# A one-core macaron block on Trainium2: packed constants, split parameter load, new step orders

## The edit

Four loads on ACT's queue (identity, expert indices, weights, tables) become one, `consts`, of 840 bytes per partition, with the indices kept as bit patterns. The load of batch 1 comes right behind it. The parameter load on SP's queue is split: norm weights and learning-rate bias ahead of `wqkv`, scale and offset behind it. The mask load moves from ahead of FFN weights 1 to behind FFN weights 2. The halving of `scl` moves from step R to the first P2 of DVE. All four step lists have new orders; of each, the beginning is shown, and further on single steps change places. The first steps of PE are now G1 P1 P2 C F where they were G1 C F P1 P2.

```diff
-NPAR = 6 * D + FD + 3 * NH
+NEARLY = 2 * D + FD + 3 * NH
+NPAR = NEARLY + 4 * D
+NCONST = P + 48 + 2 + E + 4 * TOPK
...
     "pe": """
-        G1 C F P1 P2 F F D P4 F F F D F PR D S F P3 D P1 S P2 T D S F Ta V S T D F V D P4 D F T PR D D V S
+        G1 P1 P2 C F F P4 F D D F F F PR F D P3 D S P1 F P2 S D Ta F T S D V F P4 T D V S D D PR F T D S V
...
     "act": """
-        G1 CX P1 F P2 Q F F F F F P4 N F PR F P3 P1 S S P2 T F Ta V Q N T E F V P4 S T PR F V S S T Tc1 G1 V
+        P1 G1 P2 F F CX Q F N F F P4 PR F F P3 P1 F P2 S Ta F Q T S V F T E S P4 V PR N F S T V Tc1 G1 S Tc2
...
     "dve": """
-        G G1 G C L L P1 R F P1 P2 F F F F N F F N2 F S F S G1 Z S P2 F Ta F K S N F S Tb FE N2 L Tc1 P1 Tc2 S
+        G G G1 L L P1 P1 C R P2 F F F F N N2 F F F F S S Z P2 F Ta S F S K N G1 F S Tb N2 FE Tc1 L L Tc2 P1
...
     "pool": """
-        R G G L F L P2 Q F F NR F F N F F F P2 Q F NR F Ta F N L Tc2 F P2 Q NR Ta F F L N Tc2 F F F P2 Q F
+        R G L L P2 F F Q NR N F F F F G F P2 F Q F NR F Ta F N L Tc2 F L P2 Q F NR Ta F N Tc2 F F P2 F Q F
...
             sp.dma_start(wff[:, 0:2, :], wff_d[:, 0:2, :]).then_inc(l_wff[0], 16)
+            sp.dma_start(par[:, 0:NEARLY], par_d[0:NEARLY].partition_broadcast(P)).then_inc(l_norm, 16)
             sp.dma_start(wqkv[:], wqkv_d).then_inc(l_wqkv, 16)
-            sp.dma_start(par[:], par_d.partition_broadcast(P)).then_inc(l_par, 16)
-            sp.dma_start(mask[:], mask_d).then_inc(l_mask, 16)
+            sp.dma_start(par[:, NEARLY:], par_d[NEARLY:].partition_broadcast(P)).then_inc(l_par, 16)
...
                 if i == 2:
+                    sp.dma_start(mask[:], mask_d).then_inc(l_mask, 16)
                     sp.dma_start(wo[:], wo_d).then_inc(l_wo, 16)
...
-            act.dma_start(ident[:], ident_d).then_inc(l_ident, 16)
-            act.dma_start(idx_i[:], idx_d).then_inc(l_route, 16)
-            act.dma_start(topw[:], topw_d).then_inc(l_route, 16)
-            act.dma_start(small[:], small_d).then_inc(l_small, 16)
+            act.dma_start(consts[:], consts_d).then_inc(l_consts, 16)
             act.dma_start(xs[:, 1], x_d[1].rearrange("(t p) d -> p t d", p=P)).then_inc(l_x[1], 16)
...
                 elif kind == "R":
-                    dve.wait_ge(l_par, 16)
-                    dve.wait_ge(l_small, 16)
+                    dve.wait_ge(l_norm, 16)
+                    dve.wait_ge(l_consts, 16)
                     link(dve.tensor_scalar(qknw[:, 0:D], qknw[:, 0:D], -HD ** -0.5, None, ALU.mult))
-                    link(dve.tensor_scalar(scl, scl, 0.5, None, ALU.mult))
...
                 elif kind == "P2":
                     (b, t), s = ORDER[n], n % 2
+                    if n == 0:
+                        dve.wait_ge(l_par, 16)
+                        dve.tensor_scalar(scl, scl, 0.5, None, ALU.mult)
                     dve.wait_ge(th_ready, n + 1)
-                    dve.wait_ge(l_par, 16)
```

More of the change, by code:

```diff
@@ L83 @@
-        Tc1 G1 D F Tc2 V S P3 T F P1 S V P2 O1 S T F O2 Ta S V F T O3 D V D P4 T F PR V D S F Tb T S V Tc1 T
-        D D P3 Tc2 S F O1 Ta S V O2 D O3 T F V T Tb F V Tc1 T F Tc2 D V F O1 D D O2 D O3 D""",
-    "act": """
-        G1 CX P1 F P2 Q F F F F F P4 N F PR F P3 P1 S S P2 T F Ta V Q N T E F V P4 S T PR F V S S T Tc1 G1 V
[L87 to L91, removed]
@@ L92 @@
-    "dve": """
[L93 to L98, removed]
+        G1 P1 P2 C F F P4 F D D F F F PR F D P3 D S P1 F P2 S D Ta F T S D V F P4 T D V S D D PR F T D S V
@@ new lines @@
+        Tb D Tc1 T G1 P3 Tc2 F V P1 S T P2 O1 S V O2 F T O3 Ta V D F D P4 T S F PR V Tb F T Tc1 P3 S V Tc2 F
+        P1 S P2 O1 D F T S Ta D O2 V D D F O3 T S F V P4 D D PR F Tb T F Tc1 D V Tc2 T S P3 V D O1 D S O2 O3
+        P1 T P2 G1 S Ta P4 V F T S V F T Tb V F T Tc1 PR F S P3 V Tc2 P1 F S O1 P2 T O2 S Ta V D D D O3 F D
+        D T S F Tb V T P4 Tc1 V F Tc2 PR T F P3 S P1 V P2 O1 S F Ta D D O2 S O3 T F V D T D D Tb V S G1 P4
+        Tc1 T PR F Tc2 D V S T P3 F P1 V S P2 O1 S T F O2 S V O3 Ta P4 D T F D V D T PR F V S F Tb S T Tc1 F
@@ new lines @@
+        Tc2 V S T P3 F O1 V Ta D S T O2 D D D V O3 T Tb F V Tc1 T F V Tc2 F O1 D D O2 D O3 D""",
+    "act": """
+        P1 G1 P2 F F CX Q F N F F P4 PR F F P3 P1 F P2 S Ta F Q T S V F T E S P4 V PR N F S T V Tc1 G1 S Tc2
+        P3 T V F P1 S P2 V O2 F Q S Ta F V P4 N F V S PR F Tc1 V Tc2 P3 F P1 S P2 E F T Ta Q O2 N S F V T S
+        V P4 F F PR F T Tc1 S V Tc2 T P3 V S O2 P1 P2 Ta G1 T P4 V S F T S V N Q F T V S F T Tc1 PR F P3 Tc2
+        V S P1 F S P2 E Ta V O2 S F F Q V Tc1 P4 N S F V PR Tc2 P3 P1 V F S P2 F Ta S O2 V Q N F S V P4 G1
+        Tc1 PR F S Tc2 V P3 F P1 S S V P2 T O2 S F V Ta E Q P4 T F V T PR F V N S F S T Tc1 S F Tc2 V P3 F S
+        Ta V O2 V S F V Tc1 F Tc2 V F O2""",
@@ new lines @@
+    "dve": """
+        G G G1 L L P1 P1 C R P2 F F F F N N2 F F F F S S Z P2 F Ta S F S K N G1 F S Tb N2 FE Tc1 L L Tc2 P1
+        Tc3 S F T O1 S P2 T O3 F Ta F T N S F Tb N2 P1 T Tc1 F Tc2 S Tc3 F O1 Z S P2 F Ta S F O3 K F N S F
+        Tb Tc1 N2 Tc2 F S Tc3 O1 FE L O3 P1 L L G P1 G1 S S P2 Ta F N S F Tb F Tc1 N2 F S Tc2 Tc3 S O1 F T Z
+        S Ta K F P2 T S Tb O3 T F Tc1 N L P1 F N2 Tc2 T Tc3 S F O1 S P2 F Ta O3 T S G T F G1 Tb S N Tc1 T F
+        N2 P1 Tc2 T S FE Tc3 S F O1 Z S P2 O3 F Ta F S K F S N F Tb S Tc1 N2 F Tc2 S T Tc3 O1 Ta T S F T Tb
+        F T Tc1 F Tc2 O3 Tc3 O1 F O3 FE""",
@@ L99 @@
     "pool": """
-        R G G L F L P2 Q F F NR F F N F F F P2 Q F NR F Ta F N L Tc2 F P2 Q NR Ta F F L N Tc2 F F F P2 Q F
-        NR Ta F N F F F Tc2 L L G Q P2 Ta F NR N L F F Tc2 P2 F F Ta Q F NR N Tc2 F F F P2 Q F NR Ta G N F L
-        Tc2 F F P2 Q F NR Ta F F N F Tc2 Ta F F F F Tc2 F""",
+        R G L L P2 F F Q NR N F F F F G F P2 F Q F NR F Ta F N L Tc2 F L P2 Q F NR Ta F N Tc2 F F P2 F Q F
+        NR F Ta N F F Tc2 F L L L G Q P2 Ta F NR F N Tc2 F F F P2 Ta Q F NR N Tc2 L F F F P2 Q F Ta G NR F N
@@ L103 @@
+        Tc2 F F P2 Q F NR Ta F F F N Tc2 F Ta F F F Tc2 F""",
 }
@@ L132, with build @@
 SCHEDULE = {engine: number(engine, kinds) for engine, kinds in STEPS.items()}
-def build(nc, x_d, wff_d, wqkv_d, wo_d, w02_d, w1_d, idx_d, topw_d, par_d, ident_d, mask_d, small_d, out_d):
+def build(nc, x_d, wff_d, wqkv_d, wo_d, w02_d, w1_d, par_d, consts_d, mask_d, out_d):
     ctx = ExitStack()
@@ L151, in build @@
         par = sb("par", [P, NPAR])
-        ident = sb("ident", [P, P])
-        small = sb("small", [P, 48 + 2 + E])
+        consts = sb("consts", [P, NCONST])
+        ident, small = consts[:, 0:P], consts[:, P:P + 48 + 2 + E]
+        topw = consts[:, NCONST - 4 * TOPK:NCONST - 2 * TOPK]
+        idx_i = consts[:, NCONST - 2 * TOPK:NCONST].bitcast(I32)
         mask = sb("mask", [P, 4 * P])
@@ L166, in build @@
         xs = sb("xs", [P, B, 2, D])
-        idx_i = sb("idx_i", [P, 2, TOPK], I32)
-        topw = sb("topw", [P, 2, TOPK])
         coef1 = sb("coef1", [P, 2, TOPK, E])
@@ L255, in build @@
         keep_prev, keep_cur = mask[:, 2 * P:3 * P], mask[:, 3 * P:4 * P]
-        qknw, scl, off = par[:, 0:512], par[:, 512:1024], par[:, 1024:1536]
-        ttw_w, lrb = par[:, 1536:1536 + FD], par[:, 1536 + FD:NPAR]
+        qknw, ttw_w, lrb = par[:, 0:512], par[:, 512:512 + FD], par[:, 512 + FD:NEARLY]
+        scl, off = par[:, NEARLY:NEARLY + 512], par[:, NEARLY + 512:NPAR]
         l_x = [sem(f"l_x{b}") for b in range(B)]
-        l_route, l_par, l_small, l_ident, l_mask = (sem(n) for n in ("l_route", "l_par", "l_small", "l_ident", "l_mask"))
+        l_consts, l_norm, l_par, l_mask = (sem(n) for n in ("l_consts", "l_norm", "l_par", "l_mask"))
         l_wqkv, l_wo, l_init = (sem(n) for n in ("l_wqkv", "l_wo", "l_init"))
@@ L264, in build @@
         stored = sem("stored")
-        zeroed, consts, trig_ready = sem("zeroed"), sem("consts"), sem("trig_ready")
+        zeroed, ones_ready, trig_ready = sem("zeroed"), sem("ones_ready"), sem("trig_ready")
         coef_ready, coefx_psum, coefx_ready = (sem(n) for n in ("coef_ready", "coefx_psum", "coefx_ready"))
@@ L373, in _ @@
                     pool.memset(w1ho[:], 0.0).then_inc(zeroed, 1)
-                    pool.memset(vS[:, :, :, :, HD:2 * HD], 1.0).then_inc(consts, 1)
+                    pool.memset(vS[:, :, :, :, HD:2 * HD], 1.0).then_inc(ones_ready, 1)
                 elif kind == "L":
@@ L588, in _ @@
                 if kind == "C":
-                    dve.wait_ge(l_route, 32)
-                    dve.wait_ge(l_small, 16)
+                    dve.wait_ge(l_consts, 16)
                     pick = coef1[:].rearrange("p t k e -> p (t k) e")
                     link(dve.tensor_tensor(pick, expert_no.unsqueeze(1).broadcast_to([P, 2 * TOPK, E]),
-                                           spread(idx_i[:].rearrange("p t k -> p (t k)"), 2 * TOPK, E), ALU.is_equal))
-                    link(dve.tensor_tensor(pick, pick, spread(topw[:].rearrange("p t k -> p (t k)"), 2 * TOPK, E), ALU.mult))
```

(39 more changed lines are left out.)

## What the kernel has to compute

```python
x = x + 0.5 * ffn(layernorm(x))      # batch 0 only: sum over 4 chosen experts of w * (silu(x Wg) * (x Wu)) Wd
x = x + attn(layernorm(x))           # all four batches
x = x + 0.5 * ffn(layernorm(x))

# attn, per batch: qkv = h @ Wqkv.T
#   softmax attention: rmsnorm(q), rmsnorm(k), rope, 16 heads, window 128
#   fast weights, in chunks of 128 tokens: silu(q), silu(k) * scale + offset, normalised; silu(v);
#     learning rates softplus(h @ lr_w.T + lr_b + c); update w0, w1, w2, read them with q
#   out = (attention + rmsnorm(fast)) @ Wo.T
```

## Baseline

| what | value |
|---|---|
| time, median of 3 runs (range) | 279.69 us (278.29 to 283.09) |
| profiled execution: its own time / its span | 279.31 us / 277.5 us |
| PE busy | 256.9 us (93%) |
| DVE, POOL, ACT busy | 210.6, 145.0, 134.1 us (76%, 52%, 48%) |
| PE in the chain that ended last | 77% |
| gate and up matmuls into GU (L836) | 81.8 us in 640 records |
| HBM read, written | 12.22 MB, 1.05 MB |
| DMA rate in the first five slices of 6.9 us | 269, 396, 334, 409, 355 GB/s |

### Profiler output for the unedited kernel

The page is one execution under the profiler, slowest core; times in us unless marked ns, Lnnn a source line. Parts: engine busy times, 40 slices in busy tenths (PEclk is TensorE's granted clock), DMA queues, the critical chain, the costliest instruction groups (busy, mean ns, idle before and its releaser), DMA issues.

```text
span 277.5 us, 6774 instructions
## 1 busy us (share of the span) xinstructions
PE 256.9 (93%) x2474; PEld 212.0 (76%) x2474; DVE 210.6 (76%) x631; ACT 134.1 (48%) x406; POOL 145.0 (52%) x206
## 2 busy tenths in 40 slices
PE   0299999999999999999879999999999999999996
PEld 0279878878687978887559878886878788788794
DVE  2184566998988857876686799988979788699953
ACT  1025457564654367354384662357535386643320
POOL 7018925863289238543279512975792356721431
PEclk9999999999999999999999999999999999999999
DMA  7999800000000000000000000000000000000001
GB/s 269 396 334 409 355 2 4 0 4 0 2 22 0 2 0 4 20 2 0 2 0 2 2 2 0 22 0 2 4 0 2 1 2 19 4 2 0 15 8 57
DMA packets 6224, 13.69 MB, mean 49 GB/s; under 512 B 2096, under 2 KB 4272, under 8 KB 6192
## 3 DMA queue, kind: packets, MB, share of 16 engines
q1 hardware_dynamic: 5344, 12.90, 12.3%
q10 hardware_dynamic: 848, 0.37, 0.5%
HBM read 12.22 MB, written 1.05 MB: 48 GB/s over the span
## 4 chain that ended last, share of the span: by engine, by line
PE 77%; DVE 11%; DMA 3%; ACT 3%; issue 3%; POOL 2%; ACTq 1%; DVEq 0%; POOLq 0%
PE GU L836 24%; PE DN L847 10%; PE XY L869 5%; PE PT L942 4%; PE PT L930 4%; PE SC L919 4%; PE SC L912 3%; DMA small<-small_dram 3%; PE XY L1013 3%; PE XY L871 3%; PE SC L836 3%; PE XY L997 2%; PE TR L966 2%; PE XY L983 2%; PE XY L1019 1%
## 5 line engine op out<-in xcount | busy, mean ns | idle before, releaser
L836 PE MATMUL GU<-fxT,wff 128*128 128x128 f32 x640 | 81.8, 282 | 0.9 <-DVE fb L645 0.7
L836 PEld LDWEIGHTS GU<-fxT,wff 128*128 128x128 f32 x640 | 76.4, 195 | 5.4 <-DVE fb L645 2.3
L396 POOL TENSOR_TENSOR fh<-fb,coefx 128x256 f32<-128x256 f32 x44 | 32.7, 751 | 45.0 <-DVE fb L645 34.9
L847 PE MATMUL DN<-wff,fh 128*128 128x256 f32 x176 | 44.0, 384 | 0.0
L476 ACT ACTIVATE fth<-GU 128x256 f32<-128x256 f32 x40 | 15.4, 385 | 39.7 <-PE GU L836 39.6
L847 PEld LDWEIGHTS DN<-wff,fh 128*128 128x128 f32 x176 | 31.2, 190 | 4.2 <-issue 1.1
L644 DVE SCALAR_TENSOR_TENSOR fb<-fth,GU 128x256 f32<-128x256 f32 x40 | 16.7, 417 | 6.4 <-ACT fth L476 5.4
L546 ACT ACTIVATE pS<-SC,nmax 128x128 f32<-128x128 f32 x64 | 18.3, 372 | 6.2 <-DVE nmax L723 6.2
L546 ACT ACTIVATE pS<-pS,nmax 128x128 f32<-128x128 f32 x64 | 20.2, 394 | 1.3 <-DVE nmax L713 1.2
L930 PE MATMUL PT<-ident,pS 128*128 128x128 f32 x128 | 19.7, 277 | 0.6 <-ACT oS L560 0.5
L645 DVE TENSOR_TENSOR fb<-fb,GU 128x256 f32<-128x256 f32 x40 | 16.8, 421 | 1.4
(11 more groups left out here) (152 smaller groups left out, 541.7 us busy)
## 6 DMA issues: line engine op xcount, KB each, us to landing
wff<-wff_dram SPq DMA_DIRECT2D x11, 768.0 KB, 10.2
out<-xs SPq DMA_DIRECT2D x8, 128.0 KB, 1.8
par<-par_dram SPq DMA_DIRECT2D x1, 806.0 KB, 8.4
wqkv<-wqkv_dram SPq DMA_DIRECT2D x1, 780.0 KB, 6.1
xs<-x_dram SPq DMA_DIRECT2D x3, 256.0 KB, 12.6
mask<-mask_dram SPq DMA_DIRECT2D x1, 256.0 KB, 8.9
xs<-x_dram ACTq DMA_DIRECT2D x1, 256.0 KB, 11.4
wo<-wo_dram SPq DMA_DIRECT2D x1, 256.0 KB, 12.4
```

The costliest lines, as they stand in the source:

```text
L396: pool.tensor_tensor(heads(fh[:, m % 3], 2, P), heads(fb[:, m % 2], 2, P), coefx[:, t * P:(t + 1) * P].unsqueeze(1).broadcast_to([P, 2, P] ...
L836: mm = pe.matmul(gate_up(m)[:, (2 * g + a) * P:(2 * g + a + 1) * P], wff[:, 2 * i + a, (2 * g + k) * P:(2 * g + k + 1) * P], fxT[:, t, k * ...
L847: mm = pe.matmul(DN[:, 0:D], fh[:, m % 3, a * P:(a + 1) * P], wff[:, 2 * i + a, 2 * D:3 * D], start=(i == 0 and a == 0), stop=(i == NU - 1 ...
```

## Timing with the edit

Change in run time: +0.94%.

| | before | after |
|---|---|---|
| time, median (range), 20 runs each | 279.68 us (278.29 to 283.17) | 282.43 us (282.03 to 282.99) |
| profiled execution's span | 277.5 us | 280.8 us |
| PE busy | 256.9 us | 259.0 us |
| PE idle in the span | 20.6 us | 21.8 us |

The ratio is 1.0094, with a 95% interval of 1.0078 to 1.011: the change makes the kernel slower by 0.9%, some 2.7 us. The ratio is one of fast executions alone, and so not the quotient of the two medians. Idle time in the table is span less busy time.

A forecast was written before the change was run, and what follows sets the result against it. PE, busy 93% of the span, was taken to bound the kernel, with its reachable idle time at the start. The sum was 279.7 - 2.6 + 0.2 = 277.3 us; predicted 277.2 us, range 273.8 to 280.2.

The forecast's parts named there:

- reordered steps behind the head: Steps after the start of the lists, in their new order: counted as zero, with 2 us of doubt either way.
- The coefficients stop bounding the start: Start of PE's work: packed load lands near 4 us, so routing coefficients, begun only at 10.89 us before, bound nothing.
- PE then waits for xs of batch 1: Start of PE's work: xs lands at about 7.6 us, not 14.08; the projection runs at 10.7 us; 2.6 us gained.
- The slow first matmuls stay: Start of PE's work: the projection, instead of FFN unit 0, pays for slow first matmuls, some tenths more (0.2 us).
- The parameter and mask loads bring nothing: Moved or split loads of parameters and mask: they have slack, so no gain.
- On the other side: Strongest opposing case: xs near 10 us, no PE gain, added DVE and POOL waits, about 282 us; no separate chance given.

## Review

### Why the prediction was wrong

Forecast were 277.2 us (the terms of the sum give 277.3) and no slower end than 280.2; measured were 282.43 us. The main cause is the reordered steps behind the head, which the sum put at nothing: with the new loads and the new head in place they took the kernel from 278.85 to 282.43 us, 3.6 us more.

- *The coefficients stop bounding the start, as the packed load lands near 4 us.* Right: it landed at 3.9 us (issue at 0.72 plus 3.2).
- *PE then waits for xs of batch 1, there at about 7.6 us, so that the projection starts at 10.7 us.* The mechanism was right, the size was not. It landed at 9.52 us and the projection started at 12.80. The three loads less on ACT's queue, with SP's loads changed beside them, brought it forward by 4.6 us, not by 6.5: it still took 8.3 us from its issue. In the eight other kernels that were profiled with these loads it took 6.8 to 8.0 us, which is 8.0 us at the earliest. The Trainium skill, "DMA: Bandwidth & Descriptors", section "Issuing engines are not separate DMA queues", says that loads issued from different engines end up on the same 16 DMA engines and interleave; the 8.3 us for these 256 KB, while SP's large loads were under way, are in line with it, though no run here took those away. PE's restart gained 0.65 us (12.29 to 11.64) instead of 2.6.
- *The slow first matmuls stay, and the projection pays some tenths more.* Right in kind, and the sign of the size was wrong: four of the projection's matmuls took 3.17 us instead of 1.98, and the first FFN unit 1.95 instead of 3.62, so this cost 0.5 us less than before and not 0.2 more. After two FFN units PE was 1.1 us ahead.
- *The reordered steps behind the head count as zero, with 2 us of doubt either way.* This is the step that failed. With the new loads, the new head and the old orders behind it, which is what the sum describes, the kernel took 278.85 us, 1.6 over the sum and inside the range. On that head the new orders behind it cost 3.6 us (278.85 to 282.43), more than the doubt allowed. On the old head they cost 3.7 (277.58 to 281.27), but there a wait of 2.2 us, where the old head meets the new lists, is part of it. With the new loads the new head costs another 1.2 to 1.3 us against the old one, on which PE restarted with the coefficients at 8.13 us; in the profiles 0.7 us of it arise at the head and the rest is a slow FFN unit near 144 us.
- *The parameter and mask loads bring nothing.* Not tried alone. All changes of the loads together bring 1.9 us with the old orders and 5.7 with the new ones.
- *On the other side, xs lands near 10 us, PE gains nothing, the new orders add waits on DVE and POOL, and the time is about 282 us.* The time came out so, and two of its reasons with it: xs was there at 9.52 us, and the new orders cost 3.6. But PE did gain 1.1 us at the head, and that the cost of the orders is waits on DVE and POOL was not shown. The prediction had named this way and ended its range 1.8 us short of it.

Where in the lists the 3.6 us arise is settled in part. Laid beside the kernel with the same loads and head and the old orders behind them, after falls back by 1.3 us between 32 and 134 us, by nothing in sum from there to 218 us, and by 1.3 us from there to the end; each profile has one slow FFN unit in the middle stretch. Kernels that take the old orders up to some point agree in direction: with them up to 130 us the time was 280.57 us, up to 205 us 280.68, and to the end 278.85. Their steps of 1.9, 0.1 and 1.8 us hold a slow unit in one profile and a wait of their own making in another, so they are no prices. The two places that looked worst in the trace were not the cause. Moving back the step for which PE stood 1.5 us at 140.9 us gave 282.12 us: the wait passed on to the next step, unshortened. Bringing forward also DVE's late addition into xs (180.6 us, before at 176.1) gave 282.01 us. Which steps lose the time was not found.

The slow FFN unit at 141.6 us (3.61 us against 2.05, at a mean granted clock of 0.66 from 140 to 145 us) doesn't explain the loss. With the two steps moved, one execution ran that unit at 2.05 us; it took 281.20 us, still 1.6 over the kernel before. The kernel with the old orders behind the new head had such a unit too, 3.36 us long, in a profiled execution of 279.40 us. And of the 20 runs of after, the 12 with a mean clock of 0.994 have a median of 282.56 us, the 8 with 0.999 or more 282.31 us, 2.6 us over before, though that record need not show every slow stretch. The slow unit does move single comparisons by 1.1 to 1.6 us.

A second limit would have come next. With the new loads and old orders PE restarted 4.2 us earlier and kept 2.2 us of it, as it then stood 1.48 us for FFN weights that SP issued behind twelve small loads.

### What to carry to other kernels

When a diff rewrites the order of work on every engine, price the orders apart from the rest: run the new data movement with the old orders and the other way round, since the worth of one depends on the other (the same loads were worth 1.9 or 5.7 us). A kernel joined from two lists can have a wait of its own at the joint: look for it in the trace before its time is read as a price. A wait in the trace of an engine that works through a fixed list names the step at its front, and moving that step may only hand the wait to the next one (1.52 us became 1.48): look for what the other engine does ahead of both. A gain at the start is worth what the next limit leaves of it, so ask early when the later loads arrive.

### What the runs showed of the hardware

- The granted clock in the profile does not show every slow stretch. From 0 to 20 us it reads 1.00 in before and in after, though in before the first 16 gate and up matmuls took 3.62 us and those of later units 1.95 to 2.05, and in after the first four projection matmuls 3.17 us and later ones 1.88 to 1.98. At 140 to 145 us of after it reads 0.66, where a unit took 3.61 us.
- The slow unit comes and goes between kernels with the same wait ahead of it: behind 1.5 us of idle PE the next unit took 3.61 us in after, 3.53 us with the step moved back for which PE had waited, and 2.05 us with DVE's addition into xs moved as well.
- Packing three small loads (41 KB in all) on ACT's queue into the one ahead of them brought the 256 KB load behind them from 11.4 to 8.3 us between issue and landing, and its issue from 2.68 to 1.20 us; some of SP's loads moved with it. In the eight other kernels profiled with the same loads the 8.3 us were 6.8 to 8.0.
